# A vision tower on eight cores: the experts' weights in four transfers, a new written order, and no filler products between steps

**Profile.** How to read it: one execution, slowest core, us unless ns; L and a number is a source line. 1 busy time by engine, 2 the same in 40 slices (tenths; PEclk the granted TensorE clock), 3 DMA queues, 4 the chain that set the end, 5 groups by cost and what they waited for, 6 DMA issues and landing times.

```text
span 289.6 us, 9148 instructions; the slowest of 8 cores (282.5 to 289.6 us)
## 1 busy us (share of the span) xinstructions
PE 271.8 (94%) x3404; PEld 223.1 (77%) x3404; DVE 231.3 (80%) x566; ACT 178.0 (61%) x334; POOL 85.3 (29%) x132
## 2 busy tenths in 40 slices
PE   7999999879997998999999989999999999999993
PEld 7898787758887876597698768768887778879882
DVE  7667978935697779548988699887889998899995
ACT  2047568433675697559697979868758685862100
POOL 7633140433265418010446300200233200223210
PEclk9999999955796698579999999999999999999998
DMA  7924223802152253422014630104325430100010
GB/s 159 280 65 127 45 47 84 250 6 43 44 128 43 46 129 87 84 91 61 3 25 88 168 87 4 24 4 87 108 55 164 91 101 13 38 29 28 0 41 21
DMA packets 27811, 21.70 MB, mean 75 GB/s; under 512 B 12447, under 2 KB 24885, under 8 KB 27769
## 3 DMA queue, kind: packets, MB, share of 16 engines
q1 hardware_dynamic: 24649, 15.02, 21.7%
q10 hardware_dynamic: 3120, 6.11, 7.3%
HBM read 13.89 MB, written 6.08 MB: 69 GB/s over the span
## 4 chain that ended last, share of the span: by engine, by line
PE 65%; DVE 20%; issue 7%; POOL 4%; ACT 3%; DVEq 0%; ACTq 0%; POOLq 0%
PE P L1335 12%; PE P L1314 6%; PE P L1372 4%; PE P L1404 4%; DVE acc L1830 4%; PE P L1325 4%; PE P L1166 4%; PE P L1363 4%; PE P L1229 3%; PE P L1254 3%; PE P L1298 3%; DVE nm L1640 2%; PE P L1233 2%; PE P L1231 2%; PE P L1230 2%
## 5 line engine op out<-in xcount | busy, mean ns | idle before, releaser
L1640 DVE TENSOR_REDUCE nm<-P 99x4 fp32r<-99x788 f32 x48 | 45.5, 970 | 4.8 <-PE P L1298 4.6
L1458 ACT ACTIVATE PA<-P 99x792 f32<-99x792 f32 x48 | 37.9, 831 | 15.9 <-PE P L1314 15.9
L1432 ACT ACTIVATE S<-P 99x792 int16<-99x792 f32 x48 | 39.6, 829 | 9.7 <-PE P L1325 4.7
L1830 DVE SCALAR_TENSOR_TENSOR acc<-P,gate,acc 128x192 f32<-128x192 f32 (+1 forms) x91 | 36.5, 415 | 3.2 <-PE P L1233 1.0
L1189 PE MATMUL P<-W_map_high,XT_high 128*99 128x192 f32 x96 | 25.6, 267 | 0.8 <-DVE XT_low L800 0.8
L1190 PE MATMUL P<-W_map_low,XT_high 128*99 128x192 f32 x96 | 24.6, 256 | 0.0
L1404 PE MATMUL P<-ones 99*99 99x99 f32 x174 | 24.0, 265 | 0.6 <-ACT PA L1458 0.3
L1191 PE MATMUL P<-W_map_high,XT_low 128*99 128x192 f32 x96 | 24.5, 255 | 0.0
L1335 PE MATMUL P<-PA,xp 99*32 99x198 f32 x384 | 23.6, 361 | 0.7 <-DVE acc L1830 0.6
L1335 PE MATMUL P<-SB,vB 99*32 99x198 f32 x384 | 23.6, 361 | 0.0
L797 ACT ACTIVATE SB<-S 99x792 f32<-99x792 int16 x26 | 22.2, 861 | 1.9 <-PE P L1325 1.5
(11 more groups left out here) (195 smaller groups left out, 729.2 us busy)
## 6 DMA issues: line engine op xcount, KB each, us to landing
stB<-heads_scratch SPq DMA_DIRECT2D x15, 297.0 KB, 3.4
heads_scratch<-parts SPq DMA_DIRECT2D x28, 148.5 KB, 3.3
XT<-x_dram ACTq DMA_DIRECT2D x12, 294.0 KB, 3.0
qk_high<-nm SPq DMA_DIRECT2D x96, 0.8 KB
SB<-w_e_dram ACTq DMA_DIRECT2D x1, 1536.0 KB, 7.7
XT<-x_dram SPq DMA_DIRECT2D x4, 294.0 KB, 7.1
out_dram<-acc SPq DMA_DIRECT2D x5, 192.0 KB
heads_scratch<-parts ACTq DMA_DIRECT2D x4, 148.5 KB, 2.8
```

Source lines behind the costliest of these rows:

```text
L1432: return nc.scalar.activation(dst, src, ACT.Copy, scale=scale)
L1458: nc.scalar.activation(PA[0:T, (PAIRS * i + p) % D_PARTS].rearrange("p h c r -> p h (c r)"), bank(f"soft.psc{p // 2}", i, p % 2)[0:T, :, 0 ...
L1640: v.tensor_reduce(nm[:, i % D_MAX, p], scores[:, :, :, 1:], AX.X, ALU.max, negate=True)\
L1830: v.scalar_tensor_tensor(acc[r, d, t, :], bank(f"experts.pe{u}", i)[r, o + e * W:o + (e + 1) * W], gate[r, i % D_XTC, t, 2 * q + e:2 * q + ...
```

**Starting point.**

- median of 3 runs: 292.68 us
- the profiled execution: 291.83 us
- span of its slowest core (core 5), first to last instruction: 289.6 us
- spans of the 8 cores: 282.5 to 289.6 us
- PE / DVE / ACT / POOL busy: 94% / 80% / 61% / 29% of the span
- mean granted TensorE clock of the cores: 0.926 to 0.969 of full speed

**Reference program.**

```python
tokens = patches @ W_map.T + b_map ; class token in front ; + positions        # 197 x 192
x   = layernorm over the whole image (tokens) * ln_w + ln_b
att = softmax(q k^T / 4) per head, 12 heads of 16, float32                     # "soft"
h   = tokens + att v ; one more row (cls_tok) in front                         # 198 x 192
h   = h + fixed-point attention(layernorm(h))      # q, k, v, scores, z rounded to 2^-8, no softmax
h   = h + mixture of experts(layernorm(h))         # 8 experts, the 2 best of each row
```

**Change tried.**

1. The experts' weights come in four transfers instead of one: each is one of two row chunks and one half of the columns. Each has a place of its own in the written order, and may be started by ACT or by SP. The router's weights follow the first.
2. No filler products any more, but for the 22 at the start.
3. The whole table `SEQUENCE` is another one. The durations for which it was sought differ in a few transfers, and transfers now share a bandwidth in the planner (`carried`, `LEAD`).

```diff
-    once.append(("move.W_e", {"ACT": (1300, 7300)}, None, None, ["setup.b16", "setup.bias1_b", "setup.rest"]))
+    for n, issued in enumerate((1150, 500, 500, 500)):
+        once.append((f"move.W_e{n}", {"ACT": (issued, issued + 3200), "SP": (issued, issued + 3200)}, None, None,
+                     ["setup.rest"] if n == 3 else ["setup.b16", "setup.bias1_b"]))
...
+def carried(step):
+
+    return {"move.x": 1150.0, "move.W_e": 1600.0, "move.qk": 1200.0, "move.heads": 1200.0, "move.max": 100.0, "move.rows": 600.0,
+            "experts.out": 900.0, "setup.biases_e": 800.0}.get(step if step == "setup.biases_e" else step.rstrip("0123456789"), 0.0)
...
-    FILLER, KEPT_FREE = 170.0, 100.0
+    LEAD = 1200.0
...
-        "soft.psc1": "118T 168T 236T 354T 473T 588T 752T 825T",
+        "soft.psc1": "118T 181T 261T 353T 477T 595T 747T 819T",
...
+            if carried(k[0]):
+                carrier = max(start + self.LEAD, carrier) + carried(k[0])
+                late = carrier + late - self.LEAD - carried(k[0]) - start
...
-    def place_fillers(self, begun, done, spare_bank):
-        order = self.order["PE"]
-        rooms = {k: int((begun[k] - done[before] - self.KEPT_FREE) / self.FILLER) for before, k in zip(order, order[1:])}
-        self.fillers = {k: (room, *spare_bank[k]) for k, room in rooms.items() if room > 0}
...
+        def expert_weights(engine, n):
+
+            c, half = divmod(n, 2)
+            if n < 3:
+                engine.wait_ge(*done("setup.b16"))
+                engine.wait_ge(*done("setup.bias1_b"))
+            columns = slice(half * NE * HC, (half + 1) * NE * HC)
+            engine.dma_start(We[:, c, NE:][:, columns], w_e[:, c, columns]).then_inc(experts_loaded, 16)
+            if n == 0:
+                engine.dma_start(We[:, :, 0:NE], w_r).then_inc(experts_loaded, 16)
...
-            def kept_streaming(step, i):
-
-                fillers, b, emptier = plan.fillers.get((step, i), (0, 0, None))
-                if emptier:
-                    pe.wait_ge(*done(*emptier))
-                for _ in range(fillers):
-                    mm(tiles[b // 2][0:T, b % 2, 0:T], ones[:, 0:T], ones[:, 0:T], start=True, stop=True)
...
-                kept_streaming(step, i)
                 run[step if step in run else name](i, *k)
```

More of the change, by code:

```diff
@@ L164, in step_table @@
     for part, made in enumerate(("hi", "lo")):
-        either(f"move.qk{part}", {"SP": (1040, 4000), "ACT": (900, 4000)}, f"qkv.{made} move.heads0-{D_STACK} move.heads1-{D_STACK}")
+        either(f"move.qk{part}", {"SP": (1000, 3900), "ACT": (1000, 3900)}, f"qkv.{made} move.heads0-{D_STACK} move.heads1-{D_STACK}")
     for n in (0, 1):
-        either(f"move.heads{n}", {"SP": (520, 4800), "ACT": (460, 4800)}, f"move.qk0 move.qk1 fixed.psc5-{D_STACK}")
+        either(f"move.heads{n}", {"SP": (440, 3900), "ACT": (440, 3900)}, f"move.qk0 move.qk1 fixed.psc5-{D_STACK}")
     add("qkv.vB", "ACT", (410, 533), f"qkv.v fixed.pz2-{D_V}")
@@ L241, in step_table @@
     for w, loaded, copied, rounded, taken, bias in (("b", "setup.b16 setup.bias", (574, 677), (370, 460), (670, 760), (1340, 1438)),
-                                                    ("e", "move.W_e setup.biases_e", (1380, 1495), (870, 966), (1680, 1772), (2930, 3024))):
+                                                    ("e", "move.W_e0 move.W_e1 move.W_e2 move.W_e3 setup.biases_e", (1380, 1495), (870, 966), (1680, 1772), (2930, 3024))):
         for name, engines, after in (
@@ L493, in __init__ @@
         tiling, emptier_of = None, [None] * banks
-        begun, done, spare_bank, end = {}, {}, {}, {}
+        end = {}
+        carrier = 0.0
         for k in sorted(steps, key=placed.get):
@@ L499, in __init__ @@
             emptied = [0.0 if h is None else end.get(h, math.inf) for h in emptier_of]
-            if e == "PE":
-                vacated = min(range(banks), key=lambda b: (emptied[b], b))
-                spare_bank[k] = vacated, emptier_of[vacated]
             if fills:
@@ L520, in __init__ @@
             ns, late = engines[e]
-            begun[k], done[k] = start, start + ns
+            if carried(k[0]):
+                carrier = max(start + self.LEAD, carrier) + carried(k[0])
+                late = carrier + late - self.LEAD - carried(k[0]) - start
             free[e], end[k] = start + ns, start + late
@@ L524, in __init__ @@
         self.end, self.time = end, max(end.values())
-        self.place_fillers(begun, done, spare_bank)
         self.engine, self.counts = {}, {}
@@ L718, in tower @@
         rows_moved = [sem(f"rows_moved{d}") for d in range(D_H2)]
-        ADDENDS, FLOATS, REST, ROUTER, EXPERTS = 6, 2, 12, 4, 2
+        ADDENDS, FLOATS, REST, ROUTER, EXPERTS = 6, 2, 12, 4, 5
         def made_by(step, image):
@@ L1151, in _ @@
                     maxima_to_rows(i, numbered(step)[1][0])
+                elif step.startswith("move.W_e"):
+                    expert_weights(sp, numbered(step)[1][0])
                 elif step == "move.rows":
@@ L1547, in bias_scaled @@
                 copy(bias_b, bias16, scale=2.0 ** 16).then_inc(act_done["setup"], 1)
-            def expert_weights(i):
-                act.wait_ge(*done("setup.b16"))
-                act.wait_ge(*done("setup.bias1_b"))
-                for dst, src in ((We[:, :, NE:], w_e), (We[:, :, 0:NE], w_r)):
-                    act.dma_start(dst, src).then_inc(experts_loaded, 16)
             def patches_fetched(i, k):
@@ L1568, in _ @@
                    "experts.exp": gate_exponentials,
-                   "move.x": patches_fetched, "move.W_e": expert_weights, "move.qk": lambda i, part: part_to_scratch(act, i, part),
+                   "move.x": patches_fetched, "move.W_e": lambda i, n: expert_weights(act, n), "move.qk": lambda i, part: part_to_scratch(act, i, part),
                    "move.heads": lambda i, n: heads_from_scratch(act, i, n), "move.rows": lambda i: rows_to_units(act, i)}
```

**Predicted.** It took PE as busiest, 94% of 289.6 us, with time lost to lowered clock on the slowest core. Terms summed to -4.0 from 291.83: 287.8, with 0.85 to the median 288.7, stated as 288.5 us; range 279.0 to 300.0.

**After the run.** Faster: a run takes 4.4% less time than it did.

The changed kernel took 280.56 us (median of four runs, 279.10 to 282.52), the kernel before 293.3 us: a ratio of 0.956, with a 95% interval from 0.946 to 0.967. A second comparison gave 280.08 us and 0.962 (0.954 to 0.971). So the change is about 4% faster. The forecast was 288.5 us, 1.4% faster; the sign is right and the time lies in the range, near its low end, but the gain is three times the one that was forecast. The profiled execution took 282.52 us.

A forecast was written before the change was run, and what follows sets the result against it.

The forecast's parts named there:

- the two later places: Two later half-clock stretches on core 5, worth 7.1 us; half taken as going, -3.5 us, bounds 0 and -7.1.
- The wait at 57 us: PE idle 2.72 us before a product reading image 1's last maxima, beside the weights' transfer; would go, -2.7 us.
- the clock after it: About 17 us at half clock, 58.8 to 75.9 us, would go at 0.29 us each: -5.0 us, bounds 0 and -7.1.
- The pieces: Experts' weights in four transfers instead of one: cutting itself gives nothing, 0, at worst +2 us.
- Early clock without fillers: Between 14 and 50 us, two half-clock stretches, 27.3 us in all at 0.29 each: +8.0 us, bounds 0 and +15.
- slower rival: Without fillers PE stays at 1.2 GHz through the early images, 14.5 to 50 us: +6.5, 299.2 us; chance 0.22.
- The order later: Later steps: more conversions and copies on DVE, about 6 us taken from ACT, cost +1.0 us, bounds 0 and +6.
- Fillers late or in the way: Some 24 fillers in the last stretches stand in PE's way; removing them gives -1.0 us, bounds 0 and -2.2.
- The order early: Image 0's products for q and k move ahead of 18 patch products: -0.8 us, bounds 0 and -1.5.
- no idle time over 1 us ahead of a score product at 50 to 65 us: Sign that the forecast is right: PE has no such wait in that stretch, and full clock there.
- a sign of being wrong: A half-clock stretch starting between 55 and 65 us, which would mean 293 us or more.
- the fillers covered nothing: Rival: early gaps close or are too short to cost the clock; -12.0 us, 280.7 us; chance 0.17.

The follow-up runs named there:

- e11: Changed program with the first 265 steps in the kernel before's order and engines, later ones as changed, fillers only ahead of image 1's third score products: 288.6 us, ratio 0.996.
- e9: Kernel before's order and engines in the changed program, weights in four pieces at the old place, fillers only ahead of image 1's third score products: 290.9 us, ratio 1.007.
- e10: Changed program with the first 265 steps as changed, later ones in the kernel before's order and engines, fillers only ahead of image 1's third score products: 282.4 us, ratio 0.980.
- e7: The changed kernel with fillers put back by the old rule, but only those ahead of image 1's third score products: 278.5 us, ratio 0.955.
- e2: The kernel before with its fillers after the first step left out, nothing else changed: 293.1 us, no ratio.
- e3: The kernel before with one of image 1's two last maxima issued earlier, ahead of the experts' weights, which stay one transfer: 294.1 us, ratio 1.015.
- e5: The kernel before with the experts' weights, still one transfer, moved 26 ranks later on ACT's queue: 290.8 us, ratio 0.994.
- e4: The changed kernel with the experts' weights in one transfer of 1536 KB at the first piece's place: 282.8 us, ratio 0.976.
- e12: e7 with every rank kept, but the 30 conversions and copies that had changed engine run where they ran in the kernel before: 297.4 us, ratio 1.024.
- e1: The changed kernel with fillers put back by the old rule, 89 products in its new order: 277.6 us, ratio 0.961.

**Why the prediction was right or wrong.**

The sign was right, and the size wrong by 7.9 us (288.5 against 280.56). The experiments give a path from the kernel before to the change whose steps can be set beside the terms. Its times are those of the middle core; a step's size depends on the order in which the steps are taken, as e11 shows.

| step | forecast | measured |
|---|---|---|
| no fillers behind 57 us, weights in four at the old place (before 284.3 to e9 282.6) | -1.0 | -1.7 |
| early order: wait, clock behind it, places of the pieces (e9 to e10 278.6) | -2.7 - 5.0 - 0.8 = -8.5 | -4.0 |
| late order and engines (e10 to e7 273.0) | +1.0 | -5.6 |
| no fillers early (e7 to the change 276.5) | +8.0 | +3.5 |
| sum without the two later places | -0.5 | -7.8 |

- **The wait at 57 us and the clock after it, -2.7 and -5.0.** The place holds, and so does the mechanism: the products wait for maxima beside the large transfer. The size holds where it arises: e9 and e10 differ in the whole early order, and the last maxima of image 2 come 7.5 us sooner in e10 (71.2 and 63.7 us, middle core of the profiles), against 7.7 forecast. What is left of it at the end depends on what follows: 4.0 us with the old late order (e9 to e10), 9.8 with the new one (e11 to e7), 6.6 between cores of e2. The cause was stated too narrowly. Not only the two last maxima wait: e3, with one of them ahead, waits 4.8 us, and e5 waits again at 68 us.
- **The pieces, 0.** Held, to within 0.4 to 1.1 us (e4). By the Trainium skill, DMA: Bandwidth & Descriptors, "Rules for kernel authors", two transfers to disjoint halves of the partitions serialize on the same 16 engines, and spreading over queues only saves issue time. The pieces here keep all partitions and are cut otherwise; e4 and e9 agree for them as well.
- **Early clock without fillers, +8.0. This step failed.** The mechanism came: half clock in three stretches before 57 us instead of two, 20.6 us on core 0 instead of 27.3. The price didn't: 3.5 us (e7 against the change), 0.14 to 0.17 us for a microsecond where the term had 0.29. The 0.29 was taken from cores that differ late, where all engines have work; early on PE has 28.76 us of it in 35.5 even at half clock for most of the time. That this is why it is cheap is an argument; the forecast named it against its slower rival and did not use it in its own term. The Trainium skill, TensorE: Matmul & The Clock Gate, "Why this matters for your kernels", advises against idle gaps between bursts of matmuls; the runs agree, with 3.5 us in the middle core.
- **The order later, +1.0. This step failed too, in sign.** Late order and engines of the change are worth 5.6 us in e7 against e10, 2.4 of them at equal clock, and nothing in e11 against e9. The term counted 6 us of work on DVE as a cost and gave the new order itself nothing. e12 shows that PE waits at these conversions when they are elsewhere; it doesn't show that their new place alone is a gain.
- **The two later places, -3.5.** Not settled. The slowest core is 5.0 us over the middle one before and 1.8 after in one comparison, -3.2; in two other comparisons it is 1.9 before. In the profile after no core has the place at 113 us; the one at 90 us is now at 84 us, on five cores of eight.
- **Fillers late or in the way, -1.0.** Held in kind and somewhat larger, 1.7 us (e9) and up to 1.9 (e1 against e7). In the time of a run it hardly shows, since without these fillers some cores fall later.
- **The order early, -0.8.** Doesn't show. The last maxima of image 0 come no sooner (34.7 us before, 35.5 after, 35.0 in e7).

So the miss of 7.3 us in the middle core is made of errors in both directions: early order 4.5 us less than forecast, the others 4.5, 6.6 and 0.7 us more. That the time lies in the range is partly luck: had the early order brought its 8.5 us, it would lie some 4 us lower and outside.

Of the signs, no idle time over 1 us ahead of a score product at 50 to 65 us held on all cores. Full clock there held less well: the third early stretch runs past 50 us on six cores, to 54 us at most but for core 1, where it lasts to 57 and the clock falls again at 64. That was a sign of being wrong, with 293 us or more; it came on one core, the slowest, of 280.6 us. That PE would have about 20 us less to do held, 19.8. Cores' spans still go with their clocks, core 1 against core 7 by 6.0 us for 17.9 us at half clock, 0.34. That relation says what half clock costs where cores differ, mostly late, and not what the early part costs, most of which all cores share. The rival that lay nearest in time, "the fillers covered nothing" (280.7 us), is wrong in its mechanism: they covered the early clock. The slower rival, which would decide from about 29 us of early half clock on, wasn't reached at 20.6.

What stays open: why the late order pays only behind the early one. That it meets its partners in step then, is an argument, not shown, and a part of it may be the seam in e10.

**What to carry to other kernels.**

A microsecond at half clock hasn't one price: here it was 0.14 to 0.17 us early on and about 0.3 between cores that differ late, so take it from the stretch in question. A small transfer that someone waits for belongs ahead of a big one, and cutting the big one doesn't replace that. Order and engines of such a table are one solution: of 9.6 us the early part alone gave 4.0 and the late part alone nothing, and other engines in the same order lost 19. And look whether an edit moves more than it says: one rank in e5 brought 48 filler records with it.

**What the hardware showed beyond that.**

- Transfers of 0.8 KB on SP's queue, issued behind the start of 1536 KB on ACT's, held PE for up to 4.5 us with the 1536 KB in one transfer (e2, core 6), and for 3.8 and 4.1 us with it in four, one behind the other (e9, e11).
- Two kernels with nearly the same time at half clock, 26 and 28 us, differ by 7.5 us in the middle core. The mean clock of a run doesn't tell its time.
- At 1.2 GHz a filler record takes 161 ns (27 in 4.35 us), 1.7 times the 96 ns of e5's core 7 (28 in 2.69 us), so a count of them that fits a gap at full clock overruns it at half.
